# Eight more images as f16 hi/lo products in the first convolution, with the x buffers, the halo copies and the queue order rearranged

### What is the reference?

```python
# layer 0: a 3x3 depthwise convolution, taps made per sample from the pooled input
x = x + _L0_conv_ref(_gn(x), w1, gamma, beta, mean, var, w2, b2, bias)
# layer 1: a 9x9 depthwise convolution, taps per channel
x = x + _L1_conv_ref(_gn(x), diff_metric)
# _gn: group norm over 32 groups of 3 channels, (g - mean) / sqrt(var + 1e-5)
```

### What was edited?

SPLIT goes from 2 to 3, so 24 of 32 images are f16 products. The four x buffers `xt` become two `raw` buffers, used in turn by the three split chunks, and one `x_full` for the f32 chunk; there are three `x_hi` and three `x_lo`. VectorE makes `x_lo` of the second chunk, GpSimd that of the first and third. The conv bias goes into the tables in the first block, so VectorE's `set_level` goes and `level` is loaded with the tables. The halo copies of tiles 0 to 7 (of both halves) become one run, and SyncE's order is another.

```diff
+HALO_RUNS = ((0, 2), (2, 1), (3, 1))
-SPLIT = 2
+SPLIT = 3
...
-        dve.tensor_copy(tables[:, 2, :], s["gmean"][:]).then_inc(tables_ready, 1)
+        dve.tensor_scalar(tables[:, 2, :], s["gmean"][:], bnvec[:, 7:8], None, ALU.add).then_inc(tables_ready, 1)
...
-    xt = [sb(f"xt{k}", [H, XB, W]) for k in range(XCHUNKS)]
+    raw = [sb(f"raw{i}", [H, XB, W]) for i in range(2)]
+    x_full = sb("x_full", [H, XB, W])
...
 # SyncE: loads
+            src = d["x_rows"][bass.ds(v.u, 1), :, XB * k:XB * (k + 1), :].rearrange("a h b w -> h (a b) w")
             if k < SPLIT:
-                need(sp, x_low, SPLIT * (v.u - 1) + k + 1)
+                need(sp, x_low[(k + 1) % SPLIT], v.u + (k == SPLIT - 1))
+                sp.dma_start(raw[v.stage(k)][:], src).then_inc(raw_loaded[v.stage(k)], 16)
             else:
-                need(sp, conv0_quad, QUADS * (v.u - 1) + XB // QB * (k + 1))
+                need(sp, conv0_quad, QUADS * v.u)
+                sp.dma_start(x_full[:], src).then_inc(full_loaded, 16)
...
 # SyncE: halo copies, and the order of a step
-        def halo_copies(v, w):
-            need(sp, lo_done, FILLS * v.u + HALVES * (w + 1))
+        def halo_copies(v, run):
+            need(sp, lo_done, FILLS * v.u + HALVES * sum(HALO_RUNS[run]))
...
-            if o.real and o.c == 0:
-                load_tables(o)
+            if w.real:
+                load(w, 3)
+            if o.real:
+                if o.c == 0:
+                    load_tables(o)
+                load(o, 0)
+            if a.real:
+                halo_copies(a, 1)
+            if o.real:
+                load(o, 1)
+            if a.real:
+                halo_copies(a, 2)
             if n.real:
                 load_taps(n)
-            if o.real:
-                for k in range(SPLIT):
-                    load(o, k)
-            if a.real:
-                halo_copies(a, 2)
-                halo_copies(a, 3)
             if b.real:
                 store(b)
+            if o.real:
+                load(o, 2)
             if n.real:
                 halo_copies(n, 0)
-                halo_copies(n, 1)
-            if o.real:
-                for k in range(SPLIT, XCHUNKS):
-                    load(o, k)
...
 # ScalarE: the order of a step
-            if w.real:
-                scale_x(w, 2)
...
                 scale_x(o, 0)
                 high_x(o, 0)
+                scale_x(o, 1)
             if n.real:
                 pair(n, 0, n)
+            if o.real:
+                high_x(o, 1)
             if w.real:
                 scale_x(w, 3)
-            if o.real:
-                scale_x(o, 1)
-                high_x(o, 1)
             if n.real:
                 pair(n, 2, n)
+            if o.real:
+                scale_x(o, 2)
+                high_x(o, 2)
...
 # GpSimd: the order of a step
+                if q == 0 and w.real:
+                    low_x(w, 2)
+                if q == 2 and o.real:
+                    mix(o)
                 if q == 3 and o.real:
-                    mix(o)
-                if q in (5, 7) and o.real:
-                    low_x(o, (q - 5) // 2)
+                    low_x(o, 0)
...
 # VectorE, in a step
                 if i == 6 and o.real:
-                    set_level(o)
+                    low_x(o, 1)
...
 # TensorE: conv1 waits for the runs that it reads
-            for pair in range(min(w + 2, PAIRS)):
-                need(pe, halo_in[pair], 16 * HALO_COPIES * (v.u + 1))
+            for run, (first, _) in enumerate(HALO_RUNS):
+                if first < w + 2:
+                    need(pe, halo_in[run], 16 * HALO_COPIES * (v.u + 1))
```

More of the change, by code:

```diff
@@ L121, in statistics_block @@
     w1rep = sb("w1rep", [C, C])
-    bnvec = sb("bnvec", [C, 7])
+    bnvec = sb("bnvec", [C, 8])
     first_of_group = sb("first_of_group", [C, G])
@@ L169, in _ @@
                          (first_of_group, d["first_of_group"]),
-                         (w2rot, d["w2rot"]), *((t[n], d[n]) for n in ("biasb", "mask0", "classes", "average", "ident"))):
+                         (w2rot, d["w2rot"]), *((t[n], d[n]) for n in ("mask0", "classes", "average", "ident"))):
             sp.dma_start(dst[:], src).then_inc(consts_loaded, 16)
@@ L196, in link @@
             dve.wait_ge(chain, count[0])
-        dve.wait_ge(consts_loaded, 16 * 12)
+        dve.wait_ge(consts_loaded, 16 * 11)
         dve.tensor_reduce(most["up"][:], w2rot[:], AX.X, ALU.max)
@@ L350, in _ @@
     def _(pe):
-        pe.wait_ge(consts_loaded, 16 * 12)
+        pe.wait_ge(consts_loaded, 16 * 11)
         pe.wait_ge(ones_set, 1)
@@ L387, in main_block @@
     HI, LO = 1, 0
-    table = [sb(f"table{i}", [H, TABLES, B]) for i in range(2)]
+    table = [sb(f"table{i}", [H, TABLES - 1, B]) for i in range(2)]
     hidden = [sb(f"hidden{i}", [C, B]) for i in range(2)]
     w2 = [sb(f"w2_{i}", [C, GC * K0 * K0]) for i in range(2)]
-    level = [sb(f"level{i}", [H, B]) for i in range(2)]
+    level = [sb(f"level{i}", [H, GC, B]) for i in range(2)]
     x1row = [sb(f"x1row{i}", [H, B, W]) for i in range(2)]
@@ L417, in main_block @@
     pst = psum("pst", [H, BANK])
-    x_loaded = [sem(f"x_loaded{k}") for k in range(XCHUNKS)]
+    raw_loaded = [sem(f"raw_loaded{i}") for i in range(2)]
+    full_loaded = sem("full_loaded")
     table_in = [sem(f"table_in{i}") for i in range(2)]
     hidden_in = [sem(f"hidden_in{i}") for i in range(2)]
-    scaled = [sem(f"scaled{k}") for k in range(XCHUNKS)]
+    raw_scaled = sem("raw_scaled")
+    full_scaled = sem("full_scaled")
     x_high = sem("x_high")
-    x_low = sem("x_low")
-    level_set = sem("level_set")
+    x_low = [sem(f"x_low{k}") for k in range(SPLIT)]
     wrow_parts = sem("wrow_parts")
@@ L448, in main_block @@
     lo_done = sem("lo_done")
-    halo_in = [sem(f"halo_in{w}") for w in range(PAIRS)]
+    halo_in = [sem(f"halo_in{run}") for run in range(len(HALO_RUNS))]
     pads_zero = sem("pads_zero")
@@ L464, in main_block, with halo_copy @@
     EDGE_PIXELS = {"bottom": slice(0, EDGE), "top": slice(H - EDGE, H)}
[L465 to L469, removed]
+    def halo_copy(edge, part, tile, run):
+        first, size = (LANE * FILL * n for n in HALO_RUNS[run])
+        src = tile[EDGE_PIXELS[edge], :, :].rearrange("p (h t) m -> p h (t m)", h=HALVES)[:, :, first:first + size]
+        return halo[edge][EDGE * part:EDGE * (part + 1), :, B + first:B + first + size], src
     def neighbour(edge, h, k):
@@ L494, in __init__, with stage, stage_turn @@
             self.real = not known(self.u) or 0 <= self.u < C
+        def stage(self, k):
+            return (SPLIT * self.j + k) % 2
+        def stage_turn(self, k):
+            return SPLIT * LOOP // 2 * self.turn + (SPLIT * self.j + k) // 2
     def need(eng, s, value):
@@ L521, in load @@
         def load(v, k):
+            src = d["x_rows"][bass.ds(v.u, 1), :, XB * k:XB * (k + 1), :].rearrange("a h b w -> h (a b) w")
             if k < SPLIT:
-                need(sp, x_low, SPLIT * (v.u - 1) + k + 1)
-            else:
-                need(sp, conv0_quad, QUADS * (v.u - 1) + XB // QB * (k + 1))
-            src = d["x_rows"][bass.ds(v.u, 1), :, XB * k:XB * (k + 1), :]
-            sp.dma_start(xt[k][:], src.rearrange("a h b w -> h (a b) w")).then_inc(x_loaded[k], 16)
+                need(sp, x_low[(k + 1) % SPLIT], v.u + (k == SPLIT - 1))
+                sp.dma_start(raw[v.stage(k)][:], src).then_inc(raw_loaded[v.stage(k)], 16)
+            else:
+                need(sp, conv0_quad, QUADS * v.u)
+                sp.dma_start(x_full[:], src).then_inc(full_loaded, 16)
         def load_tables(v):
@@ L532, in load_tables @@
             sp.dma_start(table[v.gslot][:].rearrange("p i b -> p (i b)"),
-                         bass.AP(row.tensor, row.offset, [[0, H], [1, TABLES * B]],
+                         bass.AP(row.tensor, row.offset, [[0, H], [1, (TABLES - 1) * B]],
+                                 runtime_checks=row.runtime_checks)).then_inc(table_in[v.gslot], 16)
+            sp.dma_start(level[v.gslot][:],
+                         bass.AP(row.tensor, row.offset + (TABLES - 1) * B, [[0, H], [TABLES * B, GC], [1, B]],
                                  runtime_checks=row.runtime_checks)).then_inc(table_in[v.gslot], 16)
@@ L545, in store @@
                              strip[v.j][B * q:B * (q + 1), :, :].rearrange("p r w -> p (r w)")).then_inc(stored[v.j], 16)
-        def halo_copies(v, w):
-            need(sp, lo_done, FILLS * v.u + HALVES * (w + 1))
+        def halo_copies(v, run):
+            need(sp, lo_done, FILLS * v.u + HALVES * sum(HALO_RUNS[run]))
             for edge in EDGE_PIXELS:
                 for part, tile in enumerate((tile_hi, tile_hi, tile_lo)):
-                    dst, src = halo_copy(edge, part, tile, w)
-                    sp.dma_start(dst, src).then_inc(halo_in[w], 16)
+                    dst, src = halo_copy(edge, part, tile, run)
+                    sp.dma_start(dst, src).then_inc(halo_in[run], 16)
```

(53 more changed lines are left out.)

### What did one profiled run look like?

The page is one execution under the profiler, slowest core; times in us unless marked ns, Lnnn a source line. Parts: engine busy times, 40 slices in busy tenths (PEclk is TensorE's granted clock), DMA queues, the critical chain, the costliest instruction groups (busy, mean ns, idle before and its releaser), DMA issues.

```text
span 4925.6 us, 127698 instructions
## 1 busy us (share of the span) xinstructions
PE 3756.0 (76%) x47584; PEld 3563.9 (72%) x47584; DVE 3594.2 (73%) x5173; ACT 2358.2 (48%) x4844; POOL 2939.0 (60%) x1111
## 2 busy tenths in 40 slices
PE   0000469988888888888988888888888888888896
PEld 0000468888788888888888888788878888888885
DVE  8999577777676777676776767677767777676773
ACT  0000345555455555555555555555555555555542
POOL 1000677766676667676776666666666766666650
PEclk9999989999999999899999999999999999999998
DMA  9999225666665666565566666665566566556656
GB/s 404 428 428 389 65 73 137 149 148 155 145 147 138 154 149 146 134 159 144 142 150 151 145 145 142 154 147 141 142 153 147 139 147 154 140 142 148 155 137 154
DMA packets 682120, 833.31 MB, mean 169 GB/s; under 512 B 90576, under 2 KB 656560, under 8 KB 656848
## 3 DMA queue, kind: packets, MB, share of 16 engines
q1 hardware_dynamic: 681200, 823.43, 62.3%
q10 hardware_dynamic: 224, 0.70, 0.0%
HBM read 432.69 MB, written 202.46 MB: 129 GB/s over the span
## 4 chain that ended last, share of the span: by engine, by line
PE 57%; SPq 17%; DMA 7%; issue 5%; ACT 2%; DVE 1%; POOL 1%; ACTq 0%; DVEq 0%; POOLq 0%
PE p L893 30%; PE p L935 22%; SPq L552 8%; DMA halo_top<-tile_lo 7%; PE pt L903 4%; SPq L567 3%; SPq L564 2%; SPq L527 2%; ACT xt L606 1%; PE pw L870 1%; DVE level L729 0%; ACT norm L624 0%; POOL band L696 0%; ACT tile_hi L634 0%; DVE tile_lo L809 0%
## 5 line engine op out<-in xcount | busy, mean ns | idle before, releaser
L696 POOL TENSOR_TENSOR band<-mask,wrow 128x1548 f32<-128x1548 f32 x768 | 2461.9, 3207 | 1306.9 <-PE p L893 1300.3
L935 PE MATMUL p<-taps_hi,tile_hi 128*128 128x192 f16 (+2 forms) x4224 | 1060.0, 254 | 495.5 <-DMA halo_top<-tile_lo 495.0
L606 ACT ACTIVATE xt<-xt,table 128x128 f32<-128x128 f32 x3072 | 1212.4, 484 | 235.8 <-DMA xt<-in_x_dram 235.8
L893 PE MATMUL p<-xt,band 128*128 128x127 f32 (+1 forms) x9216 | 1127.4, 279 | 20.3 <-issue 11.4
L634 ACT ACTIVATE tile_hi<-pt 128x512 f16<-128x512 f32 x768 | 443.5, 590 | 1430.5 <-PE pt L903 1430.3
L809 DVE TENSOR_TENSOR tile_lo<-pt,tile_hi 128x512 f16<-128x512 f32 x768 | 512.7, 687 | 792.8 <-ACT tile_hi L634 779.0
L893 PEld LDWEIGHTS p<-xt,band 128*128 128x128 f32 x9216 | 1063.8, 192 | 23.6 <-issue 23.6
L935 PE MATMUL p<-taps_lo,tile_hi 128*128 128x192 f16 (+2 forms) x4224 | 1064.0, 256 | 0.0
L935 PE MATMUL p<-taps_hi,tile_lo 128*128 128x192 f16 (+2 forms) x4224 | 1030.2, 256 | 0.0
L893 PE MATMUL p<-x_hi,band 128*128 128x127 f16 (+1 forms) x9216 | 900.5, 227 | 48.3 <-issue 21.3
L748 DVE STREAM_TRANSPOSE strip<-x1row 128x1024 f32<-128x1024 f32 x384 | 871.8, 2270 | 0.0
(11 more groups left out here) (137 smaller groups left out, 3753.3 us busy)
## 6 DMA issues: line engine op xcount, KB each, us to landing
piece<-in_x_dram SPq DMA_DIRECT2D x96, 2048.0 KB, 21.9
xt<-in_x_dram SPq DMA_DIRECT2D x384, 512.0 KB, 5.1
out_dram<-strip SPq DMA_DIRECT2D x384, 512.0 KB, 7.3
halo_bottom<-tile_hi SPq DMA_DIRECT2D x768, 80.0 KB, 2.5
halo_top<-tile_hi SPq DMA_DIRECT2D x768, 80.0 KB, 2.1
halo_bottom<-tile_lo SPq DMA_DIRECT2D x384, 80.0 KB, 2.1
halo_top<-tile_lo SPq DMA_DIRECT2D x384, 80.0 KB, 2.1
taps_hi<-padded_taps SPq DMA_DIRECT2D x96, 124.0 KB
```

Source lines behind the costliest of these rows:

```text
L606: ins = nc.scalar.activation(xt[k][:, i, :], xt[k][:, i, :], ACT.Identity, bias=table[v.gslot][:, 1, b:b + 1], scale=table[v.gslot][:, 0, ...
L696: nc.gpsimd.tensor_tensor(band_words(q).rearrange("p (n a j) -> p n a j", n=n, j=K0), t["mask0"][:].rearrange("p (a j) -> p a j", j=K0).un ...
L893: ins = nc.tensor.matmul(p0[q % 2][:, b, first:last], band, x[:, image, first + dx - 1:last + dx - 1], start=n == 0, stop=n == len(work) - 1)
L935: ins = nc.tensor.matmul(dst, data, taps, start=n == 0, stop=n == len(work) - 1, skip_group_check=True)
```

### How long did it take before?

| | value |
|---|---|
| profiled execution | 4927.77 us, span 4925.6 us |
| PE busy | 3756.0 us (76%) |
| DVE busy | 3594.2 us (73%) |
| POOL busy | 2939.0 us (60%) |
| ACT busy | 2358.2 us (48%) |
| DMA, mean | 169 GB/s |
| chain that ended last | PE 57%, SPq 17%, DMA 7%, issue 5% |

### What did the forecast say?

It took TensorE as fullest, waiting mostly for the third halo copy, with VectorE close to the limit; 44.2 - 4 - 1 - 1.5 + 1.3 = 39.0 us a step, 520 us less over 100 steps: 4400 us, 8 in 10 between 4290 and 4560.

### Faster or slower?

Change in run time: -5.7%.

The changed kernel takes 4648.49 us (median of four, 4632.78 to 4653.41) against 4924.84 us for the kernel before (median of four): a ratio of 0.9434, 95% interval 0.9408 to 0.946, or 276 us less. It is faster, as forecast, but 248 us slower than the 4400 us predicted, and outside the range. The span of the profiled execution is 4644.4 us.

The account below looks back on a forecast made before the run.

Parts of the forecast that it names:

- A step takes 44.2 us before: Main block, kernel before: VectorE's busy 711.83 us per 1000 against some 31.5 us of work put a step near 44.2 us.
- The halo wait goes, 4 us a step: TensorE's wait for the third halo copy, 4.9 us a step, was to go mostly, about 4 us.
- The products give 1.5 us a step: On TensorE, two quads a step were to take 2.04 us for 2.78 us, saving 1.5 us a step.
- The clock returns 1 us a step: TensorE's granted clock, 1.00 undisturbed against 0.93 on average, was to fall less often: about 1 us a step gained.
- The first run of copies is 1 us late: The first halo copies, issued only after all four tiles' low parts, were expected to land about 1 us late.
- VectorE's low_x costs 1.3 us and replaces a level of 1.57 us: On VectorE, low_x, estimated at 1.3 us from twice the 688 ns of 512 elements, replaces a 1.57 us level.
- ScalarE and GpSimd have room: In the main block, ScalarE and GpSimd were said to have room; no term in the sum was given to them.

### Why was the prediction right in direction and wrong in size?

**The main cause of the outcome.** The kernel became faster by 276 us because two steps in three went from 45.4 to 38.1 us: TensorE's wait for halo copies fell in each of them from 6.1 to 1.5 us, and two more quads of a step run as f16 products, which saves 1.5 us. It became no faster than that because each third step, the group step, in which a group's scales are made, went from 43.3 to 48.7 us, though its halo wait (3.3 us) went as well. Two moves in the engines' orders did this. GpSimd's low part of x chunk 0 went from behind the sixth band to behind the fourth; there it waits for ScalarE, which waits for VectorE's scales, and the fifth band and TensorE wait behind it. ScalarE scales its second x chunk ahead of the first tiles, which come 3.1 us later for it. TensorE waited 208 us for the band in 33 waits between 600 and 4500 us, against 4.9 us before (600 to 4800 us), and it waits 2.9 us a group step, against 1.0, for the means and variances behind the scales. With GpSimd's low part back behind the sixth band and the fifth band kept off the chain of scales, the group step took 46.8 us; with ScalarE's scaling behind the first tiles as well, 43.6 us, near its old length.

- *A step takes 44.2 us before.* Near: 44.7 us on average. The 31.5 us of VectorE's work behind that figure stand in no row; the 32.79 us of the row would have given 46.1.
- *The halo wait goes, 4 us a step.* Right. Between 1500 and 3500 us it fell from 233.8 us in 45 steps to 47.4 us in 48, or 4.2 us a step. The kernel before with SyncE's order alone changed, the halo copies earlier and the load of chunk 3 at the start of the next step, also took the wait away (31.6 us) and yet was 141 us slower, as the load of x chunk 0 then stood behind the copies. The wait and its price are thus seen in the traces of this change; what its parts (queue order, fewer copies, products) are worth each was not separated.
- *The products give 1.5 us a step.* Right. The new f16 quads take the 2.04 us of the old ones, and TensorE's busy time fell by 162 us, 1.7 us for each of 96 channels, some of it clock.
- *The clock returns 1 us a step.* Right only for the ordinary steps. In the one shown it is 1.00; on average over the span it went only from 0.938 to 0.948. In the group step TensorE stands idle for 7 us, and the clock is 0.50 (1.2 GHz) at the end of that stretch and in the first work behind it: a quad of 2.04 us took 4.03 us.
- *The first run of copies is 1 us late.* It cost TensorE nothing to speak of. Of the 34 halo waits, 47.4 us, only six stand at a step's first bank, which reads that run, 1.8 us in all. The other 28, 45.7 us, stand at the third bank, where the wait of the kernel before stood too: they are the rest of the old wait.
- *VectorE's low_x costs 1.3 us and replaces a level of 1.57 us.* Mis-sized: it takes 2.75 us. Alone it would take about 1.1 us by estimate (the time left of it after the end of the GpSimd band that it ran beside); the rest is that band. With one image of eight it still took 1.82 us, and the kernel was 34 us faster, with intervals that overlap. The sum also does not follow its text: it adds 1.3 us in all, where 1 us for the late copies and 1.3 less 1.57 for low_x and level make 0.7.
- *"ScalarE and GpSimd have room."* This step failed. Both have room by busy time (53% and 64% of the span), but they work in order, and a room on average says nothing of an instruction that waits for an event of one step in three. The wait of GpSimd for ScalarE, and of the tiles for ScalarE's scaling, was a term put at nothing. The sum took all steps as alike at 39.0 us; two of three were 38.1, one was 48.7. That is 9.7 us x 32 too much and 0.9 us x 64 too little, 253 us together, and the forecast was missed by 248 us. With all steps at 38.1 the kernel would, by estimate, be about 10.6 us x 32 = 340 us shorter, near 4310 us.

Three runs bound the cause. With the low part put back behind the sixth band in the group steps alone, the band wait went but the kernel took 4746.79 us, slower: GpSimd's bands now ran during VectorE's chain of scales, and two of its one-column operations took 2.1 and 3.1 us in place of 0.16 us. With the fifth band made to wait for the scales as well, they fell back to 0.17 us and the kernel took 4606.37 us. With ScalarE's tiles also made ahead of its second x chunk it took 4471.39 us, and the group steps 43.6 us. Without that wait, the low part moved back and ScalarE's tiles ahead gave 4628.42 us. So three things set the group step: the place of GpSimd's low part, its bands during the chain of scales, and the x scaling ahead of the tiles. Moving the low part back alone made the group step longer; with the bands kept clear of the chain it made it 1.9 us shorter than in the changed kernel. ScalarE's order was moved only on top of GpSimd's, so what it gives in the changed kernel alone is not shown. In the last run a group step still exceeds the others by 5.8 us. Waits that TensorE has only there make up most of that: 44.3 us in 16 steps for the means and variances, 2.8 us each, and 40.2 us for VectorE's eviction, 2.4 us each. Their causes were not tracked down.

### What carries over to other kernels?

Where a pipeline has steps of several kinds, read and sum each kind by itself, the rare ones first: an in-order engine with a third of its time free still blocks its neighbours when one instruction waits for a late event. Before moving an instruction forward in an engine's order, ask in which step its input is latest, and what stands behind it. And where VectorE's short operations form a chain that others wait for, keep GpSimd's long ones out of its time, even by an added wait.

### What did the hardware show?

- A VectorE operation with two inputs in SBUF that started while a GpSimd band ran was held until the band ended, however small it was: one column in 3055 ns on average (3.05 us in the timeline, until 0.02 us after the band's end), 159 ns with GpSimd idle. The profile shows this as busy time of VectorE, not as a wait. By the Trainium skill, SBUF — State Buffer, "Who interferes with whom", "A DVE instruction with two SBUF inputs contends with a GpSimd instruction that reads SBUF" (DVE is VectorE); the traces agree, 3055 ns for 159. The RECIPROCAL ahead of it, with one input, took 0.19 us in the middle of the same band.
- It goes the other way too: GpSimd's x_lo of 2.12 us took 3.12 us where it began during VectorE's x_lo.
- While TensorE stood for 7 us, until 2556.9, its granted clock fell from 1.00 to 0.50 (2.4 to 1.2 GHz). It was still 0.50 up to 2562, with TensorE at work again, and 1.00 from 2563: 0.71 on average over the 10 us behind the gap. The first quad took 4.03 us for 2.04. Such an idle stretch cost about 3 us beyond itself, by the three pieces of work that followed it (4.03 - 2.04, 1.07 - 0.54 and 2.11 - 1.74 us).
